# Third x1 add moved beside the m pass, half of the Q difference on VectorE, and one border copy moved into ScalarE's next period

**Profiler page.** One profiled execution on the slowest core, in us unless ns is written; L12 is line 12 of the kernel. 1 busy time (PEld: TensorE's weight loads), 2 busy tenths in 40 slices (PEclk: granted clock), 3 DMA queues, 4 the chain that ended last, 5 costly groups with the idle time before them and its releaser, 6 DMA issues.

```text
span 4607.1 us, 155634 instructions
## 1 busy us (share of the span) xinstructions
PE 4244.4 (92%) x60178; PEld 2318.3 (50%) x60178; DVE 4349.1 (94%) x4218; ACT 2127.9 (46%) x3574; POOL 1240.6 (27%) x534
## 2 busy tenths in 40 slices
PE   8999996389999999999999999999999999999998
PEld 3444444235555555455555554555555555555555
DVE  8999996789999999999999999999999999999998
ACT  1222221245555555555555545554555555555454
POOL 0000000033333333333333333333333333333332
PEclk9999995589999999999999999999999999999999
DMA  9899893246656665666566655665666656666665
GB/s 409 361 395 382 359 396 108 79 106 148 155 141 152 149 155 142 151 149 154 142 151 152 151 144 148 152 151 144 151 151 150 148 146 156 149 157 150 152 153 122
DMA packets 372648, 830.51 MB, mean 180 GB/s; under 512 B 70144, under 2 KB 71424, under 8 KB 339328
## 3 DMA queue, kind: packets, MB, share of 16 engines
q1 hardware_dynamic: 372352, 826.53, 63.4%
HBM read 554.66 MB, written 271.58 MB: 179 GB/s over the span
## 4 chain that ended last, share of the span: by engine, by line
DVE 30%; issue 16%; SPq 14%; POOL 7%; DMA 5%; PE 4%; ACT 3%; DVEq 0%; ACTq 0%; POOLq 0%
DVE e_ring L1363 10%; SPq L915 9%; POOL point L1004 7%; DVE x_ring L1348 7%; DMA x_ring<-x 5%; SPq L932 5%; DVE split L1377 4%; DVE y L1394 4%; PE acc L1055 3%; ACT split L1201 2%; DVE point L1368 2%; DVE y L1386 1%; DVE y_src L1308 1%; DVE y L1400 1%; PE area L1070 0%
## 5 line engine op out<-in xcount | busy, mean ns | idle before, releaser
L1055 PE MATMUL acc<-split,taps 64*64 64x512 f16 x43104 | 2595.8, 378 | 109.3 <-DVE y L1386 71.0
L1055 PEld LDWEIGHTS acc<-split,taps 64*64 64x64 f16 x43104 | 1444.6, 107 | 1174.0 <-issue 345.9
L1377 DVE SCALAR_TENSOR_TENSOR split<-point,cur,split 128x1032 f16<-128x1032 f32 (+1 forms) x872 | 1278.0, 1470 | 86.4 <-ACT split L1201 85.0
L1004 POOL TENSOR_TENSOR point<-e_ring 128x1032 f32<-128x1032 f32 (+1 forms) x352 | 826.6, 2349 | 1569.1 <-DVE split L1377 1560.0
L1201 ACT ACTIVATE split<-point,cur 128x1032 f16<-128x1032 f32 (+1 forms) x872 | 984.7, 1135 | 20.6 <-POOL point L1004 14.0
L1004 POOL TENSOR_TENSOR point<-x_ring 128x1032 f32<-128x1032 f32 (+1 forms) x176 | 412.7, 2345 | 1036.5 <-DVE e_ring L1363 838.6
L295 DVE BATCH_NORM_STATS2 bn<-x_pair 128x6 f32<-128x512 f32 x1024 | 620.0, 679 | 55.0 <-DMA x_pair<-x 26.5
L1348 DVE SCALAR_TENSOR_TENSOR x_ring<-area,cur,x_ring 128x1024 f32<-128x1024 f32 x520 | 648.5, 1272 | 13.0 <-PE area L1070 6.5
L1363 DVE SCALAR_TENSOR_TENSOR e_ring<-x_ring 128x2064 f32<-128x2064 f32 (+2 forms) x353 | 632.8, 1793 | 0.0
L1070 PE MATMUL area<-cols,staged 64*128 64x512 f32 x2080 | 546.3, 627 | 68.5 <-ACT staged L1186 64.4
L1194 ACT COPY x_ring<-x_ring 128x4 f32<-128x4 f32 x520 | 102.5, 197 | 1085.9 <-DVE x_ring L1348 1085.9
(11 more groups left out here) (134 smaller groups left out, 2121.1 us busy)
## 6 DMA issues: line engine op xcount, KB each, us to landing
x_ring<-x SPq DMA_DIRECT2D x2056, 128.0 KB, 2.7
x_pair<-x SPq DMA_DIRECT2D x128, 2048.0 KB, 13.5
result<-y SPq DMA_DIRECT2D x2048, 128.0 KB, 2.4
coeff_raw<-coeff_re SPq DMA_DIRECT2D x32, 128.0 KB, 2.8
coeff_raw<-coeff_im SPq DMA_DIRECT2D x32, 128.0 KB, 3.0
x_ring<-x SPq DMA_DIRECT2D x48, 64.0 KB, 2.4
modes_store<-modes_y SPq DMA_DIRECT2D x1, 2048.0 KB, 6.3
y_modes<-modes_store SPq DMA_DIRECT2D x8, 256.0 KB, 2.8
```

The costliest lines, as they stand in the source:

```text
L1004: nc.gpsimd.tensor_tensor(point_of(ch, k), a, b, ALU.subtract).then_inc(pt_ready[k], 1)
L1055: last = nc.tensor.matmul(bank[2 * C * c:2 * C * (c + 1), s], lhs, split[rows, k, g_part, c, a:a + W], start=first and a == 0 and n == 0, ...
L1377: nc.vector.scalar_tensor_tensor(half(ch, k, 1), point_of(ch, k), cur[:, ch.par, GAIN:GAIN + 1], half(ch, k, 0), ALU.mult, ALU.subtract).t ...
```

**Old kernel.**

| | before |
|---|---|
| time, median of 3 (us) | 4619.22 (4593.94 to 4622.11) |
| profiled execution, its own time (us) | 4608.92 |
| its span (us) | 4607.1 |
| TensorE busy | 4244.4 us, 92% |
| VectorE busy | 4349.1 us, 94% |
| ScalarE busy | 2127.9 us, 46% |
| GpSimd busy | 1240.6 us, 27% |
| granted TensorE clock, mean | 0.97 |
| DMA, all queues | 830.51 MB, 180 GB/s |

**Computes.**

```
# --- layer 0 ---  modes: 32 x 32 of rfftn, mixed over channels, then irfftn
x = x + _L0_conv_ref(_gn(x), L0_conv_coeff_real, L0_conv_coeff_imag, L0_conv_proj)
# --- layer 1 ---  weight: 32 x 32 x 5 x 5, reflect padding, by fft (a plain 5x5 convolution)
x = x + _L1_conv_ref(_gn(x), L1_conv_weight)
return x
```

**Patch.** GpSimd now makes only the first half of Q (one of its two row groups) and VectorE makes the second half, right behind P. The x1 add of pair 9 goes from between the y2 pass and I to the end of the period, so that it stands just ahead of the next period's m pass. ScalarE's border copy of that pair goes from behind `keep_q` to the next period, ahead of `keep_triple` (there it is pair 6). `high` of Q waits for both halves. The hunks of the prologue, which do the same for the first period, are left out.

```diff
+            q_half = sem("q_half")
...
+            def one(ring, ch, slot):
+                return ring[:, (CHUNK * (ch.um % 2) + slot) % RING]
...
                     def make_q(u):
                         pool.wait_ge(e_ready, nth(pair(u, 1 if short(u) else 3)) + 1)
-                        make(u, Q_, two(e_ring, u, 2), two(e_ring, u, 1))
+                        nc.gpsimd.tensor_tensor(point[:, Q_, 0], one(e_ring, u, 2), one(e_ring, u, 1), ALU.subtract
+                                                ).then_inc(pt_ready[Q_], 1)
...
                     def high(ch, k, before_it):
                         act.wait_ge(pt_ready[k], count(ch, LAST if k == I_ else CHUNKS))
+                        if k == Q_ and not short(ch):
+                            act.wait_ge(q_half, count(ch, LAST))
...
                             one_group(ch.b + 1, g, ch.um - 1)
+                        maybe_border(ch, 6, has_next)
                         keep_triple(ch, count(v))
...
                         keep_q(ch)
-                        maybe_border(ch, 9, has_next)
                         if more:
                             high(u, Q_, count(ch))
...
+                    def make_half_q(u):
+                        nc.vector.tensor_tensor(point[:, Q_, 1], one(e_ring, u, 5), one(e_ring, u, 4), ALU.subtract
+                                                ).then_inc(q_half, 1)
...
                         if more:
                             make_p(u)
+                            if not short(u):
+                                make_half_q(u)
                             low(u, R_)
                         if not short(v):
                             make_y2(v)
-                        maybe(x1, ch, 9, has_next)
                         if not short(ch):
                             make_i(ch)
                         if more:
                             low(u, Q_)
                         if not short(ch):
                             low(ch, I_)
+                        maybe(x1, ch, 9, has_next)
```

More of the change, by code:

```diff
@@ L1289, in _ @@
                     keep_q(first)
-                    border(pair(first, 9))
                     high(after(first), Q_, 1)
@@ L1464, in _ @@
                     make_p(first)
+                    make_half_q(first)
                     low(first, R_)
@@ L1474, in _ @@
                     make_p(after(first))
+                    make_half_q(after(first))
                     low(after(first), R_)
-                    x1(pair(first, 9))
                     make_i(first)
@@ L1479, in _ @@
                     low(first, I_)
+                    x1(pair(first, 9))
                     source_low(1, 1, SOURCE)
```

**Effect.** Faster: a run takes 1.6% less time than it did.

| | before | after |
|---|---|---|
| time, median of 4 (us) | 4612.23 (4593.94 to 4622.11) | 4539.16 (4525.36 to 4548.38) |
| ratio to before, 95% interval | | 0.9844 (0.9801 to 0.9886) |
| profiled execution / its span (us) | 4608.92 / 4607.1 | 4548.38 / 4546.5 |
| TensorE / VectorE busy in the span (us) | 4244.4 / 4349.1 | 4243.4 / 4265.2 |
| GpSimd busy (us) | 1240.6 | 1059.5 |

The kernel is faster by 1.6%, 73 us in the medians. The time before is now a median of four executions; the fourth took 4605.23 us. The last two lines are counted from the starts of the 176 m passes in the timelines. A loop period is one of periods 2 to 16 of a sample; the first is left out because it closes the turn from the sample before. The long stage became 68.7 us shorter, and the first m pass came 8.0 us later (983.15 against 975.11 us), which gives the 60.6 us between the two spans.

What follows compares the result with a forecast made beforehand. VectorE was taken to bound the long stage, TensorE close behind. Per period -1.1 + 0.1 + 0.6 - 0.2 = -0.6 us, times 176 about -105 us, forecasting 4517 us, range 4475 to 4570.

Steps and rivals of the forecast that it cites:

- The main cause: VectorE's low half of P, held by GpSimd's Z difference: covering Z with x1 add and m pass saves 1.1 us a period.
- The price: Half of Q costs VectorE 0.6 us a period; GpSimd's half, about 1.2 us, sticks out 0.1 us past the y2 pass.
- the two parts need each other: Moving the x1 add would expose GpSimd's Q difference, with only the y2 pass over it; halving Q to about 1.2 us nearly fits.
- The missed term: VectorE's waits for ScalarE's high halves, 0.5 us a period, shrink by about 0.2 us, as Q and ScalarE come earlier.
- Multiplying 0.6 us by all 176 periods: Long stage: the saving of 0.6 us in a period, times 176, gives about -105 us.
- TensorE's own work: TensorE in the long stage: 860/900 of 20.9 us, 20.0 us a period, just stays under the new 20.3 us.
- the delay of TensorE's product of Z: TensorE's first add waits for the late x1 add, delaying its Z product some 0.8 us; slack before y2 absorbs it.
- The way to no gain: TensorE's add wait closes a loop, leaving it idle each period and returning the saving: 4610 us, or 4650 if y2 waits too.

**Why the prediction was right, and which term missed.**

The kernel went from 4612.23 to 4539.16 us, 1.6% faster, because VectorE is no longer held by GpSimd: its instruction for the low half of P (low P) fell from 2.45 us to 1.28 in the median. P, Q, R, Z and I are the five difference tensors of a period, one of the 176 rounds of the long stage. The release gives about 1.1 us in a full period, and VectorE's half of Q costs 0.6 us of it.

**The main cause is right.** The prediction read low P, 2.57 us where it met GpSimd's Z difference and 1.28 us where it didn't, as a hold of VectorE by GpSimd, and expected the x1 add of pair 9, moved beside VectorE's m pass, to cover Z. That is what happened: the mean of low P over 160 periods fell by 1.06 us, where 1.1 us a period were predicted to go. With Z cut to 8 columns in the kernel before and nothing moved, low P took the same 1.28 us and the kernel 0.966 of its time before. The Trainium skill, "SBUF — State Buffer", section "Who interferes with whom", says that a VectorE instruction with two SBUF inputs contends with a GpSimd instruction that reads SBUF, and that one with at most one SBUF input, outside the 2-port modes, does not. The traces agree: low P (before) and I (with Q whole on GpSimd and the add moved), both with two inputs in SBUF, stretch to 2.57 and 2.43 us, while the m pass and the x1 add, with one operand in PSUM, keep 1.27 to 1.28 us beside GpSimd.

**The price is right.** The prediction set 0.6 us for half of Q on VectorE, and 0.1 us for what of GpSimd's half would show past VectorE's y2 pass. With half of Q alone on VectorE and nothing moved the kernel took 4699.88 us and the period grew by 0.61 us. GpSimd's half takes 1.33 us, not the 1.2 that halving 2.37 gave; the I difference, which follows the y2 pass, is held by 0.1 us (1.33 us in the timeline against 1.22 to 1.24 in kernels where it meets little or nothing of GpSimd's work).

**That the two parts need each other is right, and shown.** With the x1 add and the border copy moved alone, Q whole on GpSimd, the kernel took 4602.84 us against 4601.47: the hold went from low P to the I difference, which took 2.3 us in the mean. Half of Q alone cost 1.9%. Only together do they gain 1.6%. In the old order half of Q costs 0.61 us a period, in the new one it gives 0.35 (20.69 to 20.34).

**The missed term is VectorE's wait for ScalarE's high halves.** VectorE makes each low half from the high half that ScalarE has made. The prediction let these waits shrink by 0.2 us a period "as Q and ScalarE come earlier". In the kernel before, from the low half of R to the low half of Q:

```profile
2508.80 1.28 DVE L1377 SCALAR_TENSOR_TENSOR split<-point,cur,split 128x1032 f16<-128x1032 f32 x1
...
2512.39 1.24 DVE L1372 TENSOR_TENSOR point<-e_ring 128x1032 f32<-128x1032 f32 x1
...
2512.70 1.15 ACT L1201 ACTIVATE split<-point,cur 128x1032 f16<-128x1032 f32 x1
...
2513.89 1.29 DVE L1377 SCALAR_TENSOR_TENSOR split<-point,cur,split 128x1032 f16<-128x1032 f32 x1 [0.25 <-ACT split L1201]
```

Q does come earlier: high Q starts 2.82 us after the low half of R in the timeline after, 3.90 before. But with the x1 add gone from between them VectorE reaches the end of I earlier as well, 3.73 us after the start of low R instead of 4.83. Both sides moved by 1.1 us, and the wait stayed: 0.25 us ahead of low Q before, 0.27 after. All such waits come to 0.47 us a loop period before and 0.51 after, and to 0.49 against 0.62 us a period from 1400 to 4100 us, the few long waits at the ends of the samples included. That they hang on GpSimd's half of Q was shown by cutting that to 8 columns: they fell to 0.14 us a loop period, the period from 20.34 to 19.94 us, and the time to 0.969 of the kernel before; the same cut also frees the I difference of its 0.1 us. A loop period so gained 0.44 us, not 0.6.

**Multiplying 0.6 us by all 176 periods was too much as well.** The last 6 periods of a sample gain less: 42 of them in the first 7 samples took 875.3 us before and 865.5 after, 0.23 us each. One of them shows why. Its m pass and what follows, the timeline before and then after:

```profile
2771.53 1.24 DVE L1386 SCALAR_TENSOR_TENSOR y<-acc,unscale,triple 128x1024 f32<-128x1024 f32 x1
2772.69 0.74 DVE L1377 SCALAR_TENSOR_TENSOR split<-point,cur,split 128x516 f16<-128x516 f32 x1
...
2788.44 1.27 DVE L1386 SCALAR_TENSOR_TENSOR y<-acc,unscale,triple 64x1024 f32<-64x1024 f32 x1
```

```profile
2744.30 1.25 DVE L1396 SCALAR_TENSOR_TENSOR y<-acc,unscale,triple 128x1024 f32<-128x1024 f32 x1
2745.46 0.75 DVE L1387 SCALAR_TENSOR_TENSOR split<-point,cur,split 128x516 f16<-128x516 f32 x1
...
2761.94 1.27 DVE L1396 SCALAR_TENSOR_TENSOR y<-acc,unscale,triple 64x1024 f32<-64x1024 f32 x1
```

In this short period low P was not held before either (0.74 us for half the elements, 0.75 after), so half of Q is a cost alone, and the period goes from 16.91 to 17.64 us. The period behind it grew too, from 20.99 to 21.49 us in the mean, though its low P fell from 2.46 to 1.28 us in the one shown; what takes the gain back there no run isolates. Together the first 16 periods of seven samples gained 48.1 us, their last 6 periods 9.8, and the last sample 10.8, which add up to the 68.7 us of the long stage, where 105 were forecast. The measured 4539 us lies above the 4517 of the prediction for these two reasons, and inside its range of 4475 to 4570. The 4517 is 3 us more than 4619.22 less 105, and that starting median was 7 us above the one of four executions; without these two the forecast would have been 4507.

**TensorE is where the prediction put it.** The prediction estimated TensorE's own work at 20.0 us a period, just under the new period, and with Z cut to 8 columns in the old order the period settled at 20.00 us with TensorE busy for 99% of the stretch. It set 0.8 us for the delay of TensorE's product of Z behind the m pass: that product starts 0.86 us after the end of the m pass in the median, 0.14 before. The way to no gain that it named, that the late x1 add would close a loop through TensorE's first add, did not come about. From 1400 to 4100 us TensorE's idle time ahead of these adds is 47.4 us, of which 21.2 are put down to the x1 add (0.16 us in a period), where it was 46.6 before, and VectorE's y2 pass waits no longer for TensorE than it did, 7.5 us against 7.6. TensorE is busy for 872.46 of 900 us where it was for 859.73.

**What to carry to other kernels.**

Where GpSimd and VectorE work at the same time, look for a VectorE instruction that is longer than its like and set it against GpSimd's timeline: where both took their inputs from SBUF alone, the VectorE instruction that began later was held and ended 1.09 us after GpSimd's. VectorE passes that have an operand in PSUM ran beside GpSimd at their usual 1.27 to 1.28 us, and are what can be put there. Such cover moved to one place is missing at the other, so price both; here neither part gained by itself. When a move brings forward both an engine and what it waits for, the wait need not shrink: compare the two ends from a common start.

**What the runs showed that was not expected.**

GpSimd's time does not halve with the work: 2.34 us for 1032 elements a partition, 1.33 us for 516, 0.25 us for 8. VectorE's steps from start to start do better, 1.15 us for P and 0.60 us for half of Q, so a split between the two engines costs about 0.16 us of GpSimd's time (1.33 against half of 2.34). And taking away one engine's hold showed the next limit at once: with low P free in the old order the period fell from 20.78 us to a steady 20.00, by 0.78 us and not by the 1.2 us that low P lost, because TensorE's work fills the 20.00 us. The changed kernel with GpSimd's half of Q cut to 8 columns came to the same 20.00 us in the later loop periods of most samples. And the held instruction ends at a fixed distance behind GpSimd's: low P before, I with Q whole on GpSimd, and low P in the 63 periods of the changed kernel in which it still overlaps Z by 0.29 us all end 1.09 us after it in the median, while an overlap of up to 0.18 us cost nothing.
